# Graph layer kernel: seven of eleven rows of the clearing by DMA, four by GpSimd, and GpSimd adds the bias to all of the first thirty chunks

**Profiler page.** The page is one execution under the profiler, slowest core; times in us unless marked ns, Lnnn a source line. Parts: engine busy times, 40 slices in busy tenths (PEclk is TensorE's granted clock), DMA queues, the critical chain, the costliest instruction groups (busy, mean ns, idle before and its releaser), DMA issues. The chain is left out here.

```text
span 594.2 us, 14543 instructions
## 1 busy us (share of the span) xinstructions
PE 521.9 (88%) x4120; PEld 454.5 (76%) x4120; DVE 478.4 (81%) x1342; ACT 356.5 (60%) x1103; POOL 416.1 (70%) x431
## 2 busy tenths in 40 slices
PE   0307999999999999999999999999999999999970
PEld 0206898989998999898888888788788777788760
DVE  6703776778787878888888898898989999988884
ACT  6704767676766677766666656656565556565530
POOL 7777377777777787877777777777777776077122
PEclk9999999999999999999999999999999999999985
DMA  7979767778786999799779798879879788768433
GB/s 168 284 195 185 157 142 149 151 142 178 143 172 124 180 172 168 143 185 158 161 156 172 168 162 154 168 138 176 154 155 169 146 159 167 145 143 165 83 48 55
DMA packets 237294, 92.75 MB, mean 156 GB/s; under 512 B 216600, under 2 KB 222874, under 8 KB 237118
## 3 DMA queue, kind: packets, MB, share of 16 engines
q1 hardware_dynamic: 222332, 79.20, 67.3%
q0 software_dynamic: 12544, 6.45, 7.7%
q10 hardware_dynamic: 2340, 6.18, 3.6%
HBM read 71.60 MB, written 14.41 MB: 145 GB/s over the span
## 5 line engine op out<-in xcount | busy, mean ns | idle before, releaser
L163 POOL DMA_INDIRECT xg<-in_x_dram,src_idx x368 | 348.4, 947 | 118.3 <-issue 106.2
L985 PE MATMUL bank<-w_bd,spread 128*128 128x128 f32 x1764 | 218.5, 278 | 8.9 <-DVE placed L726 8.6
L985 PEld LDWEIGHTS bank<-w_bd,spread 128*128 128x128 f32 x1764 | 205.6, 193 | 16.4 <-DVE placed L726 16.0
L748 DVE TENSOR_TENSOR agg<-agg,bank 128x99 f32 (+4 forms) x392 | 114.2, 291 | 49.4 <-DVE agg L748 14.0
L714 DVE SCALAR_TENSOR_TENSOR spread<-bank,maps 128x1024 f32<-128x1024 f32 x98 | 119.6, 1220 | 36.1 <-DMA maps<-basis_maps 18.2
L997 PE MATMUL bank<-placed,onehot 128*128 128x198 f32 (+4 forms) x784 | 125.1, 300 | 3.5 <-DVE agg L748 2.7
L909 ACT ACTIVATE onehot<-iota_row,minus_plane 128x128 f32<-128x128 f32 x392 | 126.4, 409 | 0.0
L997 PEld LDWEIGHTS bank<-placed,onehot 128*128 128x128 f32 x784 | 107.3, 192 | 7.1 <-DVE agg L748 4.7
L881 ACT ACTIVATE sq<-bank 128x128 f32<-128x128 f32 x98 | 27.2, 278 | 104.9 <-PE bank L967 104.9
L726 DVE TENSOR_TENSOR placed<-scaled,bank 128x384 f32<-128x384 f32 (+4 forms) x98 | 65.2, 665 | 1.0 <-PE bank L985 0.9
L914 ACT ACTIVATE onehot<-onehot 128x512 f32<-128x512 f32 x98 | 61.8, 631 | 0.0
(11 more groups left out here) (118 smaller groups left out, 568.4 us busy)
## 6 DMA issues: line engine op xcount, KB each, us to landing
maps<-basis_maps SPq DMA_DIRECT2D x392, 128.0 KB
node<-in_x_dram SPq DMA_DIRECT2D x48, 256.0 KB, 5.9
out_dram<-node SPq DMA_DIRECT2D x48, 256.0 KB, 3.4
xg<-in_x_dram,src_idx POOLq DMA_INDIRECT x368
agg<-zeros ACTq DMA_DIRECT2D x1, 3072.0 KB, 13.6
agg<-zeros ACTq DMA_DIRECT2D x1, 2560.0 KB, 34.2
basis_maps<-maps_r SPq DMA_DIRECT2D x1, 800.0 KB
basis_maps<-maps_r SPq DMA_DIRECT2D x1, 640.0 KB
```

Source lines behind the costliest of these rows:

```text
L163: return nc.gpsimd.indirect_dma_start(out=rows, out_offset=None, in_=x, in_offset=bass.IndirectOffsetOnAxis(idx, 0)).then_inc(landed, 16)
L748: nc.vector.tensor_tensor(a, a, ps_win[t][:, 0:win * CW], ALU.add).then_inc(S["win_added"], 1)
L985: last = nc.tensor.matmul(ps_msg[:, 0:GT * C], spread[g % 2][:, n, :], w_bd[:, k, :], start=(n == 0), stop=(n == K - 1))
```

**Old kernel.**

| what | value |
|---|---|
| time, median of 3 runs | 596.36 us (595.72 to 596.39) |
| the profiled execution's own time | 595.67 us |
| its span in the trace | 594.2 us |
| busy: PE, PEld | 521.9, 454.5 us |
| busy: DVE, ACT, POOL | 478.4, 356.5, 416.1 us |
| POOL gathers (L163) that waited for a turned group (DVE L695) | 11.8 us in 8 waits, the longest 8.5 us |
| clearing by DMA, to landing | 3072 KB in 13.6 us, 2560 KB in 34.2 us |
| GpSimd memset of 128x1024 (L309) | 0.94 us |

**Task.**

```python
h = jnp.maximum(_layernorm(x, axis=-1), 0.0)
basis = _basis(pseudo)                       # 9 products of hat functions per edge
messages = jnp.einsum('ek,ei,kio->eo', basis, h[row], weight)
out = jnp.zeros((N, 32)).at[col].add(messages)
degree = jnp.zeros((N,)).at[col].add(1.0)
out = out / jnp.maximum(degree, 1.0)[:, None]
out = out + h @ root_w.T + root_b
return x + out
```

**Change tried.** Eleven rows of 1024 columns of `agg` were cleared by two DMAs (six and five rows). Now one DMA clears seven and GpSimd clears four with memsets, one after the four gathers of each of the early groups 1 to 4. And GpSimd adds the bias to every chunk below 30; twelve more than before, which are twelve fewer matmuls on TensorE.

```diff
-BIASES_END = 27
+BIASES_END = 30
...
-            ZERO_ROW, ZERO_ROWS = 1024, 11
+            ZERO_ROW, ZERO_ROWS = 1024, 7
...
-            ACT_CUTS = (DMA_END, DMA_END + 2600, DMA_END + 5800, DMA_END + 13200)
-            DVE_CUTS = (DMA_END + 13200, AGG_COLS)
+            POOL_PART, POOL_PARTS = 1024, 4
+            POOL_END = DMA_END + POOL_PART * POOL_PARTS
+            ACT_CUTS = (POOL_END, POOL_END + 2600, POOL_END + 5800, POOL_END + 13200)
+            DVE_CUTS = (POOL_END + 13200, AGG_COLS)
...
-                clear_rows(0, 6)
+                act.dma_start(agg[:, 0:DMA_END].rearrange("p (n z) -> p n z", n=ZERO_ROWS),
+                              zeros[:].unsqueeze(1).broadcast_to([P, ZERO_ROWS, ZERO_ROW])).then_inc(agg_zero_in, 16)
...
-                clear_rows(6, ZERO_ROWS)
...
                 for g in range(EARLY):
                     for t in range(GT):
                         gather(xg_early[:, g, t * C:(t + 1) * C], src_idx[:, g * GT + t:g * GT + t + 1], early_in[g])
+                    if 1 <= g <= POOL_PARTS:
+                        at = DMA_END + (g - 1) * POOL_PART
+                        nc.gpsimd.memset(agg[:, at:at + POOL_PART], 0.0).then_inc(agg_zero, 1)
...
             def on_pool(c):
-                return c < BIASES_END and c % 3 != 0
+                return c < BIASES_END
...
-                                sp.wait_ge(agg_zero_in, 2 * 16)
+                                sp.wait_ge(agg_zero_in, 16)
...
-                                dve.wait_ge(agg_zero_in, 2 * 16)
-                                dve.wait_ge(agg_zero, 4)
+                                dve.wait_ge(agg_zero_in, 16)
+                                dve.wait_ge(agg_zero, 4 + POOL_PARTS)
```

More of the change, by code:

```diff
@@ L269, in make_hats @@
                               edge_attr[full_groups * EG:E, :].rearrange("(g e) d -> g (e d)", g=1)).then_inc(attr_in, 16)
-                def clear_rows(n0, n1):
-                    act.dma_start(agg[:, n0 * ZERO_ROW:n1 * ZERO_ROW].rearrange("p (n z) -> p n z", n=n1 - n0),
-                                  zeros[:].unsqueeze(1).broadcast_to([P, n1 - n0, ZERO_ROW])).then_inc(agg_zero_in, 16)
                 act.wait_ge(consts_made, 1)
```

**Predicted.** TensorE bounds the first 350 us, then GpSimd becomes the limit at about steps 50 to 69: 596.4 + 7.2 (4.7 late gathers, 2.5 landing) - 1 (earlier start) = 602.6 us; predicted 602.5 us, range 598.5 to 606 us.

**Outcome.** New time over old: 1.0092, so slower.

| | median | runs |
|---|---|---|
| before | 596.04 us (595.03 to 596.39) | 4 |
| after the change | 600.83 us (600.49 to 601.86) | 4 |

The ratio is 1.0092, with a 95% interval of 1.0074 to 1.0111: the change costs 4.8 us. The profiled execution of the kernel after took 600.49 us, with a span of 598.8 us.

The account below looks back on a forecast made before the run.

Parts of the forecast that it names:

- GpSimd has no slack: GpSimd never waits between groups 12 and 90; each bias costs it 1.2 us, eleven before group 69's gathers cost 13 us.
- Where GpSimd becomes the limit: GpSimd was to be the limit from about step 50 to step 69, its lead over VectorE melting.
- the start would move by only about a microsecond: Less DMA traffic at the start may bring the first steps, and GpSimd with them, forward by about 1 us.
- the memsets and chunk 0's bias cost nothing before group 12: Four memsets of 0.94 us each and chunk 0's bias fall where GpSimd waited 8.5 us, so cost nothing.
- The landing: Time for the last gather of group 69 to land, estimated at 2 to 3 us and added to the delay.
- The sum: 596.4 us before, plus 7.2 us for late gathers and landing, less 1 us for the start: 602.6 us.
- TensorE's gain: Twelve bias matmuls fewer, 0.22 us each, save TensorE 2.6 us and some VectorE waits; swallowed where GpSimd is the limit.

**Why the prediction was right, and where its terms were off.**

**The main cause.** The change makes the kernel slower because GpSimd's sequence of gathers and bias adds becomes what the steps wait for, from about group 31 to group 59, and the change puts more adds into it. With the clearing part alone the kernel took 589.65 us; with the same clearing and the twelve biases computed by nobody 590.11 us; with the twelve on GpSimd 600.83 us. The adds cost 10.7 us, and the clearing part, worth 5.7 us by itself, does not make up for them. With the biases moved and the clearing left as it was, the kernel took 603.56 us, 8.2 us above the kernel before. So beside the moved biases the clearing part brings only 2.7 us: the steps could start some 8.6 us earlier, but what counts is that group 12's gathers end 2.6 us earlier (74.5 against 77.1 us).

**That GpSimd has no slack: right.** It was 70% busy on the page of the kernel before, which looks like room, but the profile books about 0.3 us before each gather as issue. Its rate was 41 instructions in 50 us before (from 100 to 500 us), and it is that in each stretch from 50 to 500 us after. Two gathers with a bias between them start 2.4 us apart and without one 1.25 us, so a bias costs the sequence 1.2 us: the prediction had this from one pair of rows. From group 12 to group 69 the gathers of the kernel before took 306.0 us and those of the kernel after 318.8 us, 12.8 us more, against 13 us forecast.

**Where GpSimd becomes the limit: off.** The prediction put this at about step 50 to step 69 and reckoned at group 69, with the remark that the lead of GpSimd over VectorE melts. Its own two figures show the lead growing, from 5.9 us at group 62 to 8.4 us at group 69. The lead melts before: in the kernel before it is 24.1 us at group 12 and smallest, 4.0 us, at group 57. After the change, with the steps up to 13 us ahead of before, VectorE waits for rows at groups 31 to 59, 14.1 us in all, and at no group behind. The last three biases of the change, those of chunks 27, 28 and 29, come behind the gathers of groups 64, 66 and 68. They put the gathers back by 3.5 us more and `turn` by nothing (4.2 us behind at group 60, 3.9 us at group 69).

**That the start would move by only about a microsecond: wrong; it moved by 8.6 us.** This was the most mis-sized term. The clearing's second DMA held up the maps of the first step, and VectorE waited 18.2 us for them; with 2 MB less of zeros it waits 9.5 us, and the steps start 8.6 us earlier. The wait of 18.2 us stands in the trace of before, and the prediction leaves it out. The prediction said that the start moves GpSimd as much as the steps; in fact it moves GpSimd by less. GpSimd had waited 8.5 us for a free buffer at group 12; that wait is gone, the memsets (2.5 us) and the bias of chunk 0 (1.2 us) stand in its place, and group 12's gathers end 4.5 us earlier, at 74.5 and not at 79.0 us.

**That the memsets and chunk 0's bias cost nothing before group 12: wrong.** They would be hidden in a wait of 8.5 us, but the same change takes that wait away. With the four rows cleared by ScalarE, the kernel took 598.03 us, so the memsets cost 2.4 to 2.8 us of the total, although they run at the very start. The bias of chunk 0 was not tried by itself; with it on GpSimd and not computed by TensorE, the gathers of group 12 end 1.1 us later than with the clearing part alone (74.5 against 73.4 us).

**The landing: too short.** It was estimated at 2 to 3 us behind the last gather. At the 14 groups where VectorE waited for the rows, `turn` starts 3.1 to 4.8 us behind the end of the last gather.

**The sum.** The forecast let the gathers of group 69 end at 398 us, 4.7 us behind the time at which their rows were used before, added 2.5 us for the landing and took off 1 us for the start: 6.2 us. Measured, these gathers end at 393.3 us, 0.2 us ahead of the old use at 393.5 us, and `turn` follows 4.1 us later: 3.9 us. Behind it the steps lose another 1.2 us until group 95 and have half of it back at the last group, which is turned 4.6 us later than before. So 600.83 us came out for 602.5, inside the range, and in part by luck: the start gave GpSimd 4.5 us where 1 us was reckoned, the landing was 1.6 us longer, the drift behind group 69 was not foreseen, and group 69, at which the forecast reckoned, lies ten groups behind the last wait for rows. The shift of `turn` happens to be nearly the same at both places (4.2 us at group 60).

**TensorE's gain: swallowed, as forecast, but mis-sized.** The estimate was 0.22 us of occupancy for each bias matmul, 2.6 us in all. Between `turn` of groups 9 and 27, with three such biases in between, the kernel before took 87.2 us and the kernel after 85.5 us: 0.55 us each, as a bias matmul also made VectorE wait behind it. VectorE's add of the root product waited for the bias matmul for 15.2 us in all before (a row of the page) and for 1.4 us in 6 waits after:

```profile
L770 DVE TENSOR_TENSOR node<-node,bank 128x512 f32<-128x512 f32 x49 | 33.4, 682 | 15.3 <-PE bank L1044 15.2
```

```profile
  PE bank L1046: 1.4, 6
```

With all twelve computed by nobody, the kernel was 4.1 us ahead of the clearing alone at group 38, and 0.2 us at group 62.

**What stays open.** The 1.2 us lost between groups 69 and 95. The kernels in which TensorE adds no bias before chunk 30 all drift against the kernel before by 1.2 to 1.6 us between groups 71 and 95; the clearing alone, with the old biases, drifts by 0.1 us. In the kernel after, nearly all of it falls into three steps, those that begin with `turn` of groups 72, 84 and 92, with 0.3 to 0.4 us each. In each of them VectorE idles about 0.35 us longer before one instruction, and the profile names nothing that it waited for. Behind `turn` of group 84, before and then after:

```profile
486.12 0.36 DVE L748 TENSOR_TENSOR agg<-agg,bank 128x198 f32 x1
```

```profile
490.89 0.36 DVE L750 TENSOR_TENSOR agg<-agg,bank 128x198 f32 x1 [0.49 <-issue]
```

So the profile shows no other engine that is late there; why VectorE itself is, no run shows. Also open: that the adds cost by their time in GpSimd's queue, and not by a disturbance of other engines, rests on the times of the gathers, which shift by just the 1.2 us of each add, and on the steps, which keep their old pace as long as the gathers are ahead; it was not tried by itself. And the clearing part alone with its four rows cleared by ScalarE was not run.

**What to carry to other kernels.**

An engine that mostly issues gathers can be the limit at 70% busy: compare the time at which each item is ready with the time at which it is used, along the whole run, look for the place where this lead is smallest (here 4.0 us at group 57), and add up what the change puts in front of that item. A slack at the start (here a wait of 8.5 us) is not to be spent if the same change starts the consumer earlier. And where two parts of a change are joined, take them apart: here the clearing alone was worth 5.7 us, and the biases ate it and 4.8 us more.

**What the runs showed of the hardware.**

From about 35 us on, the gathers of 128 rows kept nearly the same pace in all six kernels: where GpSimd had neither to wait nor to add between them, the median was 1.25 us from start to start. In the kernel after, where VectorE waited for the rows, 3.1 to 4.8 us went by from the end of the last gather's 0.94 us to their use, with the DMA engines busy for 76 to 86% of the time between 200 and 300 us. The Trainium skill, "DMA: Bandwidth & Descriptors", section "Anatomy of one DMA — SWDGE (gpsimd) path", has a fit of 2.0 us plus bytes over 436e3 for one DMA issued on GpSimd's path, which makes 2.04 us for the 16 KB of a gather; that is an estimate by that page, and the measured times are longer here, beside the other traffic.

GpSimd adds 128x512 f32 in 1.28 us (median of the bias adds); VectorE's add of the same shape, with one operand in PSUM, takes 0.68 us. The Trainium skill, "GPSIMD Engine Reference", section "Engine selection", gives GpSimd as about two times slower for operations of two inputs; the trace agrees, with 1.9.

The cost of clearing by DMA was not in its own wait but in another queue: 2 MB of zeros less on ScalarE's queue brought the first maps on SyncE's queue 8.6 us earlier.
